# A residual store awaited by another engine, first loads ahead of a padding, and gathered rows awaited tile by tile, at the boundary of two stages

## The chip, the cores and the metric

The kernel runs on one core of one Trainium2 chip. Times are device microseconds (us) of that core; lower is better. Engines: TensorE (PE, its weight loads PEld), VectorE (DVE), ScalarE (ACT), GpSimd (POOL) and SyncE (SP), which mostly issues transfers.

## The reference

Two layers on 4 sequences of 512 tokens with 512 features, float32; each of the four blocks adds its result to the residual x:

```python
x = x + mamba_block(layernorm(x))          # state-space mixer
x = x + moe(layernorm(x))                  # this case's place
x = x + attention(layernorm(x))
x = x + low_rank_experts(layernorm(x))

def moe(x2d):                              # 2048 tokens, 32 experts, top 6, F = 352
    w, idx = top_k(softmax(x2d @ wg_router.T), 6)        # weights made to sum to one
    # each token's row goes to its six experts (at most 768 rows an expert)
    ye = (silu(xe @ w_gate[e]) * (xe @ w_up[e])) @ w_down[e]
    return sum_over_six(w * ye) + (silu(x2d @ ws_gate) * (x2d @ ws_up)) @ ws_down
```

## The kernel before

The kernel is one program of stages, each a block of per-engine instruction streams that ends in a barrier of all engines. The order inside a stage is written out by hand: engines wait on semaphores, and a semaphore counts 16 for each finished transfer and 1 for each finished instruction.

**Router stage** (lines 599 to 1006). For each sequence b it normalises x, stores the normalised rows to the DRAM tensor `xn_rows` (L689), scores and ranks the experts, scatters row numbers into the DRAM tensor `slots` (GpSimd, L705), and computes the shared expert. VectorE adds the shared expert's output to the residual `xs` in SBUF (L903), four tiles a sequence. SyncE waits for the four (L692) and stores that sequence's 512 residual rows to the DRAM tensor `x_rows` (L693), counting on `x_stored`. At the end of its stream SyncE waits for all stores of `xn` (L695) and of `x` (L696). The stage ends in the barrier at L1005; then a block of its own, `clear_semaphores` (L79 to L83), lets VectorE clear the router's semaphores one by one, between two barriers.

**Experts' stage** (`experts`, from L1009, called with the name "e"). Experts are sorted by their number of rows: nine rounds of two experts with 4 tiles of 128 rows each, then seven rounds of two with 3 tiles. A second call ("e4") treats what is longer and runs only if it is needed. In a round, q = 0 and 1 name the two experts.

- SyncE (`load_expert`, L1141) reads the expert's number (L1143), loads its list of row numbers and weights from `slots` into `idx` (L1146), then gate, up and down weights into single buffers `raw_g`, `raw_u`, `raw_d` (L1132, L1135, L1138 and L1139), each once the earlier expert's has been split. Ahead of the first expert it waits for VectorE's two paddings (`prep`, L1168): zeros in `h` (L1337) and in the last part of `raw_d` (L1338).
- GpSimd (`one_round`, L1194) takes the row numbers over (L1203) and issues one indirect gather for each tile of 128 rows from `xn_rows` into `xg` (L1205), all four counting on `xg_ld[q]`. From the second round on it also adds the outputs of the round before into `x_rows` by indirect transfers (L1188).
- ScalarE and VectorE split each weight into a high and a low part (L1234, L1297), first gate, then up, then down, and only then come to the first tile: its high part (L1240) and its low part (L1302).
- TensorE (`turn`, L1347) waits at the first tile of an expert for all its gathers, transposes the tile into one PSUM bank (L1355), which the next transpose reuses once the low part has been taken, and then multiplies (L1361 to L1363).

The quoted functions show the streams that the change touches.

Of the kernel before, what the change touches and what calls it, by code (L numbers as in the profile page):

```python
# [21 lines left out]
P = 128  # L22
SEQS, SEQ, D = 4, 512, 512
TPS = SEQ // P
# [18 lines left out]
COMMON, LONG = 4, 18  # L43
# [552 lines left out]
        clear_semaphores(nc, sems)  # L596


def router(nc, io, xs, cst, tbl, zi, order, most, scattered, dr):

    with ExitStack() as ctx:
        def sb(name, shape, dt=F32):
# [4 lines left out]
        def sem(name):  # L607
            sems.append(ctx.enter_context(nc.semaphore("r_" + name)))
            return sems[-1]
# [41 lines left out]
        w_lo_ready = [sem(f"w_lo_ready{j}") for j in range(3)]  # L651
        raw_ld = [sem(f"raw_ld{j}") for j in range(3)]
        w_ld, prep, wr_hi, wr_lo = sem("w_ld"), sem("prep"), sem("wr_hi"), sem("wr_lo")
        step, pstep, x_stored = sem("step"), sem("pstep"), sem("x_stored")
        ln_var, ln_sd, xn_ready, xn_stored = sem("ln_var"), sem("ln_sd"), sem("xn_ready"), sem("xn_stored")
        xT_ps, x_hi_ready, x_lo_ready = sem("xT_ps"), sem("x_hi_ready"), sem("x_lo_ready")
        lg_ps, lg_ready, pe_ready = sem("lg_ps"), sem("lg_ready"), sem("pe_ready")
# [17 lines left out]
        @block.sync  # L675
        def _(eng):
            eng.dma_start(w_r[:, :, :], io["w_r"].rearrange("(k p) n -> p k n", p=P)).then_inc(w_ld, 16)
            for j, n in enumerate(("ws_gate", "ws_up")):
                eng.dma_start(raw[j][:, :, :], io[n].rearrange("(k p) n -> p k n", p=P)).then_inc(raw_ld[j], 16)
            whole = FS // P  # L680

            eng.wait_ge(prep, 3)
            eng.dma_start(raw[2][:, 0:whole, :], io["ws_down"][0:whole * P, :].rearrange("(k p) n -> p k n", p=P))\
               .then_inc(raw_ld[2], 16)
            eng.dma_start(raw[2][0:FS - whole * P, whole, :], io["ws_down"][whole * P:, :]).then_inc(raw_ld[2], 16)

            with eng.Fori(0, SEQS) as b:
                eng.wait_ge(xn_ready, b * TPS + TPS)
                eng.dma_start(dr["xn"][0:TOKENS, :].rearrange("(b t p) d -> b p t d", p=P, t=TPS)[b], xn[:, :, :])\  # L689
                   .then_inc(xn_stored, 16)  # L690
                eng.wait_ge(x_stored, b * 16)
                eng.wait_ge(x_upd, b * TPS + TPS)  # L692
                eng.dma_start(dr["x"][0:TOKENS, :].rearrange("(b t p) d -> b p t d", p=P, t=TPS)[b],  # L693
                              xs[:, bass.ds(b * TPS, TPS), :]).then_inc(x_stored, 16)
            eng.wait_ge(xn_stored, 16 * SEQS)  # L695
            eng.wait_ge(x_stored, 16 * SEQS)  # L696

        @block.gpsimd
        def _(eng):
# [306 lines left out]
        clear_semaphores(nc, sems)  # L1006


def experts(nc, io, cst, zi, order, dr, name, parts, most=None, also=False):  # L1009


    with ExitStack() as ctx:
# [65 lines left out]
        ps = ctx.enter_context(nc.psum_tensor(f"{name}_ps", [P, 8, 512], F32))  # L1078
        idx_ld = [sem(f"idx_ld{i}") for i in range(2)]
        xg_ld = [sem(f"xg_ld{i}") for i in range(2)]  # L1080
        w_ld = [sem(f"w_ld{j}") for j in range(3)]
        hi_ready = [sem(f"hi_ready{j}") for j in range(3)]
        lo_ready = [sem(f"lo_ready{j}") for j in range(3)]
# [19 lines left out]
                return nullcontext()  # L1103
            return eng.If(eng.value_load(most, min_val=0, max_val=TOKENS + P) > COMMON * P)

        def rounds(eng, one_round):
            for s, (lo, hi) in enumerate(BOUNDS):
                one_round(lo, s)
                if hi - lo > 2:
                    with eng.Fori(lo + 1, hi - 1) as i:  # L1110
                        one_round(i, s)
                if hi - lo > 1:
                    one_round(hi - 1, s)

        def at_begin(i):
            return isinstance(i, int) and i == 0
# [10 lines left out]
        @block.sync  # L1127
        def _(eng):
            whole = F // P

            def load_gate(e):
                eng.dma_start(raw_g[:, :, :], io["w_gate"][e]).then_inc(w_ld[0], 16)  # L1132

            def load_up(e):
                eng.dma_start(raw_u[:, :, :], io["w_up"][e]).then_inc(w_ld[1], 16)  # L1135

            def load_down(e):
                eng.dma_start(raw_d[:, 0:whole, :], io["w_down"][e]).then_inc(w_ld[2], 16)  # L1138
                eng.dma_start(raw_d[0:F - whole * P, whole, :], io["w_rest"][e]).then_inc(w_ld[2], 16)  # L1139

            def load_expert(i, s, q):  # L1141
                c, r, first = count(i, s), i * 2 + q, parts[s][2]
                e = eng.value_load(order[0:1, bass.ds(r, 1)], min_val=0, max_val=EXPERTS - 1)  # L1143
                after(eng, xg_ld[q], half_tiles(i, s) * 16)
                after(eng, ws_ready, r - 1)
                eng.dma_start(idx[:, q, 0:c, :], dr["slots"][0:SLOTS, :].rearrange("(r p) o -> p r o", p=P)  # L1146
                              [:, bass.ds(e * CT + first, c), :], allow_slow_non_contiguous=True).then_inc(idx_ld[q], 16)
                for j, part in enumerate((load_gate, load_up, load_down)):

                    after(eng, hi_ready[j], r)  # L1150
                    after(eng, lo_ready[j], r)
                    part(e)

            def store_part(i):
                eng.wait_ge(a_lo_ready, i + 1)
                eng.dma_start(dr["w_hi"][i], a_hi[:, :].bitcast(F32)).then_inc(a_stored, 16)
                eng.dma_start(dr["w_lo"][i], a_lo[:, :].bitcast(F32)).then_inc(a_stored, 16)

            def one_round(i, s):
                for q in range(2):  # L1160
                    load_expert(i, s, q)
                if also:
                    if not at_begin(i):
                        store_part(i - 1)
                    eng.dma_start(a_raw[:, :], io["w_att"][i]).then_inc(a_ld, 16)

            with if_reached(eng):
                eng.wait_ge(prep, 2)  # L1168

                for s, (lo, hi) in enumerate(BOUNDS):  # L1170
                    for i in range(lo, hi):
                        one_round(i, s)
                if also:
                    store_part(ROUNDS - 1)
                    eng.wait_ge(a_stored, 32 * ROUNDS)

        @block.gpsimd
        def _(eng):
# [15 lines left out]
            def one_round(i, s):  # L1194
                chain = Steps(eng, pstep)
                c = count(i, s)
                for q in range(2):
                    eng.wait_ge(idx_ld[q], i * 16 + 16)
                    after(eng, xT_ps, tiles_to(i, s, q))
                    if not at_begin(i):  # L1200

                        take_rows(q, chain)
                    chain.done(eng.tensor_tensor(idxp[:, q, 0:c], idx[:, q, 0:c, 0], zi[:, 0:c], ALU.add))  # L1203
                    for k in range(c):
                        eng.indirect_dma_start(xg[:, q, k, :], None, dr["xn"],  # L1205
                                               bass.IndirectOffsetOnAxis(ap=idxp[:, q, k:k + 1], axis=0))\
                           .then_inc(xg_ld[q], 16)
                    if not at_begin(i):
                        add_rows(i - 1, s, q, chain)

                    after(eng, y_ready, tiles_to(i, s, q))
                    eng.tensor_tensor(ws[:, q, 0:c], idx[:, q, 0:c, 1].bitcast(F32), none[:, 0:c], ALU.add).then_inc(ws_ready, 1)
                chain.clear()

            with if_reached(eng):
                chain = Steps(eng, pstep)
                chain.done(eng.memset(none[:, :], 0.0))
                chain.done(eng.memset(idxp[:, :, :], 0))
                chain.clear()
                rounds(eng, one_round)  # L1220
                chain = Steps(eng, pstep)
                for q in range(2):
                    take_rows(q, chain)
                    add_rows(ROUNDS - 1, len(parts) - 1, q, chain)
                for q in range(2):
                    eng.wait_ge(y_added[q], half_tiles(ROUNDS, len(parts) - 1) * 16)
# [119 lines left out]
        def _(eng):  # L1346
            def turn(i, s, n):  # L1347
                t = tiles(i, s) + n
                r, q, c = place(i, s, n)
                if c == 0:  # L1350
                    eng.wait_ge(xg_ld[q], (half_tiles(r, s) + count(r, s)) * 16)

                after(eng, x_lo_ready, t)
                for k in range(KD):
# [1007 lines left out]
def program(nc, io):  # L2362
    with ExitStack() as ctx:
# [3 lines left out]
        zi = ctx.enter_context(nc.sbuf_tensor("zi", [P, TPS * TOP_K], U32))  # L2367
        order = ctx.enter_context(nc.sbuf_tensor("order", [1, EXPERTS], U32))
        most = ctx.enter_context(nc.sbuf_tensor("most", [1, 1], U32))
        scattered = ctx.enter_context(nc.semaphore("scattered"))  # L2370
        dr = {"xn": nc.dram_tensor("xn_rows", (TOKENS + CAP, D), F32).ap(),
              "x": nc.dram_tensor("x_rows", (TOKENS + CAP, D), F32).ap(),
              "w_hi": nc.dram_tensor("att_hi", (KVH * KD, P, ATT), F32).ap(),
              "w_lo": nc.dram_tensor("att_lo", (KVH * KD, P, ATT), F32).ap(),
              "slots": nc.dram_tensor("slots", (SLOTS + SEQ * TOP_K, 2), U32).ap()}
        mamba(nc, io, xs, cst, tbl, zi, dr)
        router(nc, io, xs, cst, tbl, zi, order, most, scattered, dr)
        experts(nc, io, cst, zi, order, dr, "e", [(LONG // 2, COMMON, 0), ((EXPERTS - LONG) // 2, COMMON - 1, 0)], also=True)

        experts(nc, io, cst, zi, order, dr, "e4", [(LONG // 2, CAP // P - COMMON, COMMON),  # L2380
                ((EXPERTS - LONG) // 2, CAP // P - COMMON + 1, COMMON - 1)], most=most[0:1, 0:1])
        attention(nc, io, xs, cst, dr)
        low_rank(nc, io, xs, cst, tbl)
# [60 lines left out]
```

## Time and profile before

| | us |
|---|---|
| median of three runs | 2884.4 |
| lowest and highest run | 2881.6, 2886.11 |
| the profiled execution | 2886.61 |
| its span, first to last instruction | 2884.5 |
| TensorE busy in the span | 2686.9 (93%) |
| VectorE, ScalarE, GpSimd busy | 1577.7, 1191.6, 790.8 |
| mean granted clock of TensorE | 0.961 |

The router's last vector addition starts at 1030.0 us, the experts' stage begins near 1039 us, and its last rows are added at 1827.0 us of the span. Times in the rows are counted from the span's start. A busy time is that of an engine's instructions; a wait is the idle time ahead of an instruction, put down to what came last.

### The profile page before, as it was taken

The page shows a single profiled execution, that of the slowest core. Times are in us where ns is not written, and L with a number is a line of the kernel's source. Part 1 is how long each engine was busy: PE and PEld are TensorE (multiplying, and loading weights), DVE is VectorE, ACT ScalarE, POOL GpSimd, SP SyncE. Part 2 cuts the span into 40 slices and gives each one's busy share as a digit, 9 for nine tenths or more (in the row PEclk, how much of TensorE's full clock was granted, in tenths as well). Part 3 has the DMA queues.
Part 4 walks back from the last instruction along what each step waited for, and adds up shares of the span by engine and source line. Part 5 has one row for each costly group of instructions (what it writes and reads, how often), then busy time and mean ns, then how long its engine had stood idle before and what let it go on. Part 6 is the DMA issues. An engine that isn't in the chain of part 4 may idle for free. (4 is left out here: it accounts for less than half of the span.)

```text
span 2884.5 us, 39331 instructions
## 1 busy us (share of the span) xinstructions
PE 2686.9 (93%) x13858; PEld 2121.5 (74%) x13858; DVE 1577.7 (55%) x2917; ACT 1191.6 (41%) x2348; POOL 790.8 (27%) x837
## 2 busy tenths in 40 slices
PE   7899999999599969999999999699999999999799
PEld 4565656656477759999999999577777787787577
DVE  5565755646544334444444555256666656666564
ACT  4333342333222224444444555255555555555331
POOL 0431414324034434444444544211111111111000
PEclk9999999999699979999999999899999999999989
DMA  5000000000200047777777887632232322221011
GB/s 214 1 1 1 1 0 0 0 0 1 76 30 30 30 160 180 210 197 180 212 190 200 236 234 212 212 123 97 103 103 89 103 89 103 90 100 59 5 40 44
DMA packets 139181, 285.11 MB, mean 99 GB/s; under 512 B 29580, under 2 KB 46732, under 8 KB 138988
## 3 DMA queue, kind: packets, MB, share of 16 engines
q1 hardware_dynamic: 108300, 219.17, 22.1%
q0 software_dynamic: 28608, 59.89, 10.3%
q10 hardware_dynamic: 2128, 4.19, 0.4%
q8 instruction: 81, 1.33, 0.2%
q14 instruction: 64, 0.52, 0.1%
HBM read 219.68 MB, written 66.88 MB: 99 GB/s over the span
## 5 line engine op out<-in xcount | busy, mean ns | idle before, releaser
L1361 PE MATMUL e_ps<-e_w_hi,e_x_hi 128*128 128x352 f32 x912 | 314.4, 345 | 0.0
L1362 PE MATMUL e_ps<-e_w_lo,e_x_hi 128*128 128x352 f32 x912 | 296.7, 325 | 0.0
L1363 PE MATMUL e_ps<-e_w_hi,e_x_lo 128*128 128x352 f32 x912 | 295.4, 324 | 0.0
L1668 ACT ACTIVATE t_pr<-t_ps,t_nb,t_rs 128x128 f32<-128x128 f32 (+3 forms) x256 | 156.8, 616 | 260.8 <-DVE t_nb L1785 260.7
L1188 POOL DMA_INDIRECT x_rows<-e_yo,e_idxa x114 | 182.7, 1603 | 32.2 <-POOL e_idxa L1187 32.2
L1919 PE MATMUL t_ps<-t_w_hi,t_x_hi 128*128 128x512 f32 (+1 forms) x512 | 181.9, 355 | 6.8 <-ACT t_qr L1633 5.4
L1979 PE MATMUL t_ps<-t_kT,t_qT 128*128 128x512 f32 (+3 forms) x512 | 177.3, 445 | 3.3 <-issue 3.3
L1240 ACT ACTIVATE e_x_hi<-e_ps 128x512 fp32r<-128x512 f32 x114 | 68.1, 598 | 267.9 <-PE e_ps L1355 267.9
L509 PE MATMUL a_ps<-a_xnT,a_w_in 128*128 128x512 f32 x384 | 174.6, 618 | 0.0
L1361 PEld LDWEIGHTS e_ps<-e_w_hi,e_x_hi 128*128 128x128 f32 x912 | 173.3, 190 | 0.0
L1921 PE MATMUL t_ps<-t_w_hi,t_x_lo 128*128 128x512 f32 (+1 forms) x512 | 173.2, 338 | 0.0
L1920 PE MATMUL t_ps<-t_w_lo,t_x_hi 128*128 128x512 f32 (+1 forms) x512 | 173.2, 338 | 0.0
L1362 PEld LDWEIGHTS e_ps<-e_w_lo,e_x_hi 128*128 128x128 f32 x912 | 172.9, 190 | 0.0
L1363 PEld LDWEIGHTS e_ps<-e_w_hi,e_x_lo 128*128 128x128 f32 x912 | 172.0, 189 | 0.0
L1307 DVE TENSOR_TENSOR e_h_lo<-e_ps,e_h_hi 128x384 fp32r<-128x384 f32 x114 | 63.6, 558 | 166.3 <-ACT e_h_hi L1255 166.3
L509 PEld LDWEIGHTS a_ps<-a_xnT,a_w_in 128*128 128x128 f32 x384 | 76.1, 199 | 95.4 <-issue 95.2
L1302 DVE TENSOR_TENSOR e_x_lo<-e_ps,e_x_hi 128x512 fp32r<-128x512 f32 x114 | 78.8, 691 | 122.8 <-ACT e_x_hi L1240 122.8
L1205 POOL DMA_INDIRECT e_xg<-xn_rows,e_idxp x114 | 131.8, 1156 | 35.4 <-issue 25.7
L1805 DVE TENSOR_TENSOR t_pT_lo<-t_ps,t_pT_hi 128x512 fp32r<-128x512 f32 (+1 forms) x176 | 112.3, 638 | 52.4 <-ACT t_pT_hi L1678 52.0
L381 DVE SCALAR_TENSOR_TENSOR a_acc<-a_raw,a_cw,a_acc 128x512 f32<-128x512 f32 x144 | 120.2, 841 | 36.5 <-ACT a_acc L286 33.1
L1582 POOL TENSOR_TENSOR t_ssq<-t_ssq,t_eps 128x4 f32<-128x4 f32 x64 | 12.7, 199 | 459.6 <-DVE t_ssq L1772 459.6
L1361 PE MATMUL e_ps<-e_w_hi,e_h_hi 128*128 128x512 f32 x342 | 134.7, 394 | 1.4 <-DVE e_h_lo L1307 1.4
(330 smaller groups left out, 6874.8 us busy)
## 6 DMA issues: line engine op xcount, KB each, us to landing
t_w_hi<-att_hi SPq DMA_DIRECT2D x32, 1024.0 KB, 5.2
t_w_lo<-att_lo SPq DMA_DIRECT2D x32, 1024.0 KB, 7.5
e_raw_g<-in_w_gate SPq DMA_DIRECT2D x32, 704.0 KB, 4.1
e_raw_u<-in_w_up SPq DMA_DIRECT2D x32, 704.0 KB, 4.1
e_raw_d<-in_w_down SPq DMA_DIRECT2D x32, 512.0 KB, 4.0
e_a_raw<-in_w_att SPq DMA_DIRECT2D x16, 640.0 KB, 10.5
att_hi<-e_a_hi SPq DMA_DIRECT2D x16, 640.0 KB, 6.4
att_lo<-e_a_lo SPq DMA_DIRECT2D x16, 640.0 KB, 8.5
```

The costliest lines, as they stand in the source:

```text
L381: ins = eng.scalar_tensor_tensor(acc[:, m % 2, :], raw[:, m % 2, k:k + SEQ], cw[:, m, k:k + 1], acc[:, m % 2, :], ALU.mult, ALU.add)
L509: mm = eng.matmul(ps[:, 2 + m % 4, :], w_in[:, k, c0:c0 + P], xnT[:, k, :], start=(k == 0), stop=(k == KD - 1))
L1188: eng.indirect_dma_start(dr["x"], bass.IndirectOffsetOnAxis(ap=idxa[:, q, c:c + 1], axis=0), yo[:, q, c, :], None, compute_op=ALU.add).the ...
L1205: eng.indirect_dma_start(xg[:, q, k, :], None, dr["xn"], bass.IndirectOffsetOnAxis(ap=idxp[:, q, k:k + 1], axis=0))\
L1361: eng.matmul(out, hi, w_hi[w][:, q, k, :], start=(k == 0), stop=False)
L1362: eng.matmul(out, hi, w_lo[w][:, q, k, :], start=False, stop=False)
L1363: mm = eng.matmul(out, lo, w_hi[w][:, q, k, :], start=False, stop=(k == ks - 1))
L1668: ins = eng.activation(pr[:, (g * NU + u) % PRS, k * w:(k + 1) * w], ps[:, (g * NU + u) % 2, k * w:(k + 1) * w], ACT.Exp, bias=nb[:, c:c + 1],
L1919: eng.matmul(out, xh, wh, start=(k == 0), stop=False)
L1920: eng.matmul(out, xh, wl, start=False, stop=False)
L1921: mm = eng.matmul(out, xl, wh, start=False, stop=(k == ks - 1))
L1979: eng.matmul(ps[:, bank, k * w:(k + 1) * w], qT[:, par, h, chunk(i)], kT[:, par, 0:w], start=True, stop=False)
```

## The change

Three edits at this boundary. The wait for the residual's store leaves the router's stream on SyncE; its semaphore, now `kept`, outlives the router's stage, and GpSimd waits for it in the experts' stage after its first round, ahead of the first add into `x_rows`. The wait for the two paddings moves from the head of SyncE's stream to the place ahead of the first expert's `raw_d`. The first expert's gathers each count on a semaphore of their own (`first_ld`), and TensorE waits for each before it transposes that tile; SyncE waits for all four before it loads the third expert's list. The counts on `xg_ld[0]` are lowered by the four landings that no longer count there.

```diff
@@ router
-                eng.wait_ge(x_stored, b * 16)
+                eng.wait_ge(kept, b * 16)
                 eng.wait_ge(x_upd, b * TPS + TPS)
                 eng.dma_start(dr["x"][0:TOKENS, :].rearrange("(b t p) d -> b p t d", p=P, t=TPS)[b],
-                              xs[:, bass.ds(b * TPS, TPS), :]).then_inc(x_stored, 16)
+                              xs[:, bass.ds(b * TPS, TPS), :]).then_inc(kept, 16)
             eng.wait_ge(xn_stored, 16 * SEQS)
-            eng.wait_ge(x_stored, 16 * SEQS)
@@ experts
+        first_ld = [sem(f"first_ld{c}") for c in range(parts[0][1])] if also else None
...
-        def rounds(eng, one_round):
+        def rounds(eng, one_round, begun=False):
             for s, (lo, hi) in enumerate(BOUNDS):
-                one_round(lo, s)
+                if s > 0 or not begun:
+                    one_round(lo, s)
...
+        def skipped(q):
+            return parts[0][1] if also and q == 0 else 0
@@ experts, SyncE
-                after(eng, xg_ld[q], half_tiles(i, s) * 16)
+                after(eng, xg_ld[q], (half_tiles(i, s) - skipped(q)) * 16)
+                if also and r == 2:
+                    for ld in first_ld:
+                        eng.wait_ge(ld, 16)
...
                 for j, part in enumerate((load_gate, load_up, load_down)):
+                    if r == 0 and j == 2:
+                        eng.wait_ge(prep, 2)
...
             with if_reached(eng):
-                eng.wait_ge(prep, 2)
@@ experts, GpSimd
+                        first = also and at_begin(i) and q == 0
                         eng.indirect_dma_start(xg[:, q, k, :], None, dr["xn"],
                                                bass.IndirectOffsetOnAxis(ap=idxp[:, q, k:k + 1], axis=0))\
-                           .then_inc(xg_ld[q], 16)
+                           .then_inc(first_ld[k] if first else xg_ld[q], 16)
...
-                rounds(eng, one_round)
+                one_round(0, 0)
+
+                eng.wait_ge(kept, 16 * SEQS)
+                rounds(eng, one_round, begun=True)
@@ experts, TensorE
-                if c == 0:
-                    eng.wait_ge(xg_ld[q], (half_tiles(r, s) + count(r, s)) * 16)
+                if also and isinstance(r, int) and r == 0 and q == 0:
+                    eng.wait_ge(first_ld[c], 16)
+                elif c == 0:
+                    eng.wait_ge(xg_ld[q], (half_tiles(r, s) + count(r, s) - skipped(q)) * 16)
```

## Rows read from the trace of the kernel before

**Rows 1.** TensorE's waits, 1050 to 1840: engine line waited for: us, times, longest
```profile
PE e_ps L1355 <- DMA e_xg<-xn_rows,e_idxp: 23.0, 1, 23.0
...
PE e_ps L1355 <- DVE e_x_lo L1302: 1.4, 1, 1.4
```

**Rows 2.** Timeline: start us, us, engine, line, op, names [idle before <-releaser]
```profile
1030.03 0.69 DVE L903 TENSOR_TENSOR xs<-xs,r_ps 128x512 f32<-128x512 f32 x1 [3.91 <-PE r_ps L989]
1030.95 0.38 SPq L693 DMA_DIRECT2D x_rows<-xs  x1
...
1039.43 0.48 DVE L1338 MEMSET e_raw_d<- 128x512 f32 x1
1040.95 0.40 SPq L1146 DMA_DIRECT2D e_idx<-slots  x1
...
1043.08 0.39 SPq L1139 DMA_DIRECT2D e_raw_d<-in_w_rest  x1
1043.41 1.01 POOL L1205 DMA_INDIRECT e_xg<-xn_rows,e_idxp  x1 [0.28 <-POOL e_idxp L1203]
...
1051.44 1.48 ACT L1234 ACTIVATE e_w_hi<-e_raw_d 128x1536 fp32r<-128x1536 f32 x1 [2.46 <-DMA e_raw_d<-in_w_rest]
...
1052.96 1.80 DVE L1297 TENSOR_TENSOR e_w_lo<-e_raw_d,e_w_hi 128x1536 fp32r<-128x1536 f32 x1 [2.32 <-ACT e_w_hi L1234]
...
1052.98 1.12 PE L1355 MATMUL e_ps<-cst,e_xg 128*128 128x128 f32 x4 [22.98 <-DMA e_xg<-xn_rows,e_idxp]
...
1054.76 0.69 DVE L1302 TENSOR_TENSOR e_x_lo<-e_ps,e_x_hi 128x512 fp32r<-128x512 f32 x1
...
1055.51 1.12 PE L1355 MATMUL e_ps<-cst,e_xg 128*128 128x128 f32 x4 [1.41 <-DVE e_x_lo L1302]
...
1069.98 0.20 POOL L1192 TENSOR_TENSOR e_idxs<-e_idxp,zi 128x4 uint32<-128x4 uint32 x1 [11.68 <-PE e_ps L1355]
```

**Rows 3.** SyncE's waits over the span, columns as in rows 1
```profile
SPq L79 <- PEq L79: 8.9, 2, 5.5
...
SPq L696 <- DMA x_rows<-xs: 3.7, 1, 3.7
...
SPq L1143 <- DVE e_raw_d L1338: 0.8, 1, 0.8
```

**Rows 4.** Line 693, the residual's four stores: issue to landing
```profile
DMA to landing us min/median/max: 4.3/4.4/4.6
```

**Rows 5.** Line 1005, the router's barrier: ns min/median/max, first and last start
```profile
L1005 POOLq DRAIN  x1: 8012/8012/8012, 1021.5 to 1021.5; - x1
L1005 PEldq DRAIN  x1: 4682/4682/4682, 1025.4 to 1025.4; - x1
L1005 DVEq DRAIN  x1: 622/622/622, 1030.1 to 1030.1; - x1
...
L1005 SPq DRAIN  x1: 7/7/7, 1035.5 to 1035.5; - x1
```

**Rows 6.** Line 1420, the barrier ahead of the low-rank stage, same columns
```profile
L1420 SPq DRAIN  x1: 122/122/122, 2648.4 to 2648.4; - x1
```

**Rows 7.** Line 1543 from 2647 to 2649, SyncE's two loads ahead of that drain
```profile
DMA to landing us min/median/max: 5.7/6.8/8.0
```

**Rows 8.** Line 83, VectorE's clearing of semaphores, columns as in rows 5
```profile
L83 DVEq EVENT_SEMAPHORE_RANGE_CLEAR  x97: 54/54/54, 749.3 to 1038.8; - x97
```

**Rows 9.** Line 1205 from 1043 to 1048, the first expert's four gathers
```profile
DMA to landing us min/median/max: 5.7/6.3/6.7
```

**Rows 10.** Stretches: length, busy PE, PEld, DVE, ACT, POOL, granted clock, DMA, GB/s
```profile
756.00:770.00 14.00, 7.96 (x36) 7.08 (x36) 10.23 (x20) 7.78 (x8) 0.00 (x0) 0.50 0.99 350
1010.00:1013.40 3.40, 3.38 (x9) 2.64 (x10) 3.26 (x5) 0.00 (x0) 2.49 (x4) 0.54 0.02 1
1055.50:1061.40 5.90, 5.89 (x21) 5.90 (x22) 0.69 (x1) 1.82 (x3) 2.18 (x4) 0.50 0.98 311
```

**Rows 11.** Line 1146 from 1040 to 1042, the first list of rows
```profile
DMA to landing us min/median/max: 1.9/1.9/1.9
```

More of the change, by code:

```diff
@@ L596, in mamba, with router @@
         clear_semaphores(nc, sems)
-def router(nc, io, xs, cst, tbl, zi, order, most, scattered, dr):
+def router(nc, io, xs, cst, tbl, zi, order, most, scattered, kept, dr):
     with ExitStack() as ctx:
@@ L653, in router @@
         w_ld, prep, wr_hi, wr_lo = sem("w_ld"), sem("prep"), sem("wr_hi"), sem("wr_lo")
-        step, pstep, x_stored = sem("step"), sem("pstep"), sem("x_stored")
+        step, pstep = sem("step"), sem("pstep")
         ln_var, ln_sd, xn_ready, xn_stored = sem("ln_var"), sem("ln_sd"), sem("xn_ready"), sem("xn_stored")
@@ L1006, in router, with experts @@
         clear_semaphores(nc, sems)
-def experts(nc, io, cst, zi, order, dr, name, parts, most=None, also=False):
+def experts(nc, io, cst, zi, order, kept, dr, name, parts, most=None, also=False):
     with ExitStack() as ctx:
@@ L2369, in program @@
         most = ctx.enter_context(nc.sbuf_tensor("most", [1, 1], U32))
-        scattered = ctx.enter_context(nc.semaphore("scattered"))
+        scattered, kept = ctx.enter_context(nc.semaphore("scattered")), ctx.enter_context(nc.semaphore("kept"))
         dr = {"xn": nc.dram_tensor("xn_rows", (TOKENS + CAP, D), F32).ap(),
@@ L2376, in program @@
         mamba(nc, io, xs, cst, tbl, zi, dr)
-        router(nc, io, xs, cst, tbl, zi, order, most, scattered, dr)
-        experts(nc, io, cst, zi, order, dr, "e", [(LONG // 2, COMMON, 0), ((EXPERTS - LONG) // 2, COMMON - 1, 0)], also=True)
-        experts(nc, io, cst, zi, order, dr, "e4", [(LONG // 2, CAP // P - COMMON, COMMON),
+        router(nc, io, xs, cst, tbl, zi, order, most, scattered, kept, dr)
+        experts(nc, io, cst, zi, order, kept, dr, "e", [(LONG // 2, COMMON, 0), ((EXPERTS - LONG) // 2, COMMON - 1, 0)], also=True)
+        experts(nc, io, cst, zi, order, kept, dr, "e4", [(LONG // 2, CAP // P - COMMON, COMMON),
                 ((EXPERTS - LONG) // 2, CAP // P - COMMON + 1, COMMON - 1)], most=most[0:1, 0:1])
```

## The prediction

> **What bounds the kernel now.** I began with the stage that the change touches, and in it with the list of TensorE's waits. Over the whole stage (1050 to 1840) two of any size stand at its very start, 23.0 us for the gathered rows and 1.4 us for the low part of the first tile [rows 1]; one more as short comes at its very end. In between nothing but TensorE's own work sets the pace, so a microsecond taken off the start is a microsecond off the end, and what follows (the stage's end barrier, attention, low rank) moves as a block. The question is how much earlier the first dense matmul comes.
>
> The start in order of time [rows 2]. VectorE adds the last tile of the router's output at 1030.03; SyncE issues the store of that sequence's residual at 1030.95 and waits for it. Then two barriers with VectorE's clearing of the router's semaphores between them; then VectorE pads raw_d (from 1039.43, for 0.48) and SyncE, which waited for that, issues the first expert's row list at 1040.95. GpSimd gathers from 1043.41, the weights land, ScalarE takes the high part of raw_d at 1051.44, VectorE the low part at 1052.96. TensorE transposes tile 0 at 1052.98, ScalarE takes its high part, VectorE its low part at 1054.76, TensorE transposes tile 1 at 1055.51, and dense work starts there. SyncE's own waits give the stalls: 3.7 us for the store, 0.8 us for the padding, and 8.9 us at the two clearings of the program [rows 3].
>
> **Part 1, the residual store.** Removed: SyncE's wait of 3.7 us [rows 3]. The store lands 4.3 us after its issue [rows 4], at 1030.95 + 4.3 = 1035.25, and SyncE's drain at the barrier comes at 1035.5 [rows 5]; without the wait it comes at 1035.5 - 3.7 = 1031.8. What is late next? The other engines' drains end at 1021.5 + 8.0 = 1029.5 (GpSimd), 1025.4 + 4.7 = 1030.1 (TensorE) and 1030.1 + 0.6 = 1030.8 (VectorE) [rows 5], all ahead of 1031.8; SyncE stays last and the whole 3.7 us goes. Does the drain itself hold for a store in flight? The nearest row is SyncE's drain ahead of the low-rank stage at 2648.4: it took 122 ns [rows 6] while the two loads issued just ahead of it landed 5.7 and 8.0 us after their issue [rows 7]. So I take nothing for it; the other end is the full 3.7 us. One semaphore fewer is cleared: 97 clears run in the program [rows 8] in 8.9 us of barrier wait [rows 3], 0.09 us each.
>
> Added: the same wait on GpSimd, after its first round and ahead of its second. By 1035.25 the store is in, and in the new time GpSimd gets there past 1050, some 15 us later. Queued behind the wait are the copy of the row numbers, the next gathers and all the adds into x_rows; in the kernel before the first of them waited 11.68 us for TensorE anyway (the row at 1069.98) [rows 2]. Its cost is nothing; that cover ends only if the store took more than 15 us longer.
>
> **Part 2, the padding.** SyncE's wait of 0.8 us at the stage's start goes [rows 3], and the row list, the gate and the up weights go out that much earlier. The wait now stands ahead of raw_d; queued behind it are the two raw_d loads and everything of the second expert. The padding ends at 1039.91, 0.8 us after SyncE leaves the barrier, and the list goes out 1.04 us after SyncE is let go (1039.91 to 1040.95) [rows 2]; so the padding is done before even the list is out, the moved wait is met when SyncE comes to it behind the two other loads, and raw_d moves by 0.8 us as well. GpSimd follows the row list, so gathers and weights shift together and compete for the DMA engines as before. 0.8 us, all on the path; the low end is 0, if the gathers or the weights were held by something else.
>
> **Part 3, tile by tile.** The four gathers are issued from 1043.41 and land 5.7 to 6.7 us after their issue [rows 2, 9]. The first can be in at 1043.41 + 6.7 = 1050.1, where TensorE now waits until 1052.98 for the fourth: 2.9 us on that wait. But ScalarE has raw_d's high part ahead of the tile's (from 1051.44 for 1.48, so to 1052.92), and VectorE has raw_d's low part ahead of the tile's, from 1052.96 for 1.80, so to 1054.76: exactly when the tile's low part starts now [rows 2]. The second transpose needs that low part, and the dense matmuls follow it. So I take 0 for this part; the high end is 2.9 us, should VectorE's order not bind. The added waits: TensorE waits on a semaphore per tile in the first half round; tiles 1 to 3 land by 1052.98 in the time of before, ahead of their transposes from 1055.51 on. SyncE waits on the four semaphores ahead of the third expert's row list, where before it waited on one for the same landings; behind it are loads that the stage takes far later. The waits inside the loops count four landings fewer, and TensorE waits at none of them now [rows 1].
>
> **The clock.** Dense work starts at the granted 1.2 GHz, after an idle stretch of over 20 us, and stays there for 5.9 us (1055.5 to 1061.4, share 0.50) [rows 10]. After a short pause in the router the low level held for only some 3.4 us of dense work (1010.0 to 1013.4, share 0.54) [rows 10]. The idle stretch shrinks by a fifth only, so I take the same 5.9 us; if it were 3.4 the time would gain another 2.5 / 2 = 1.2 us, and I allow as much for a longer one.
>
> **The sum.** 3.7 + 0.1 + 0.8 + 0 = 4.6 us. The profiled execution took 2886.6 us for a span of 2884.5, so 2.1 us lie around it; it would become 2882.0. Against the median of the runs shown, 2884.4, it stands 2.2 us high (they go from 2881.6 to 2886.1), so I take the difference from the median: 2879.8, 0.16% faster. About 0.2% (5.8 us, so 2878.6) is what a measurement of this kernel can tell from no change, and the forecast lies just inside.
>
> **A rule on the new overlap.** The store lands at 1035.25; the row list, 4.6 us earlier, goes out at 1036.3, 1.0 us later, and lands 1.9 us after that [rows 2, 11]. The Trainium skill (DMA: Bandwidth & Descriptors, section Queues, rings and completion order) states that a DMA's semaphore increment lands only after every earlier write of that DMA engine, across its queues. By that rule an unfinished store would hold the row list's semaphore; by the rows here there is nothing left to hold, and the sum stays.
>
> **The rivals.**
> 1. *The stall only moves* (chance 0.08). The drain or the barrier holds for the store after all. Then only parts 2 and the one clear are left, 0.9 us: 2883.5. For it: no row shows a drain with a store to memory in flight. Against: the 122 ns of the drain with loads in flight.
> 2. *The store's tail delays the row list* (0.06). With the store as slow as the slowest landing of this start, 8.3 us (1043.08 to 1051.4 for raw_d's rest [rows 2]), it would be in at 1039.3 instead of 1035.25, and a list held by it would be 1.0 us late against 1036.3 + 1.9 = 1038.2: 2880.8. Against: its four landings take 4.3 to 4.6 us [rows 4].
> 3. *Tile-wise rows count* (0.07). The tile's parts aren't held by raw_d's, and 2.9 us more go: 2876.9. Against: both engines run in program order.
> 4. *Slower: the clock stays low* (0.06). Tile 0's transposes now run alone and TensorE idles again until the low part is there. In the router's first stretch (756 to 770) TensorE, busy for 7.96 of 14 us in pieces, had a share of 0.50 throughout [rows 10]. Should the first 20 us of the experts' stage stay at 1.2 GHz in the same way, (20 - 5.9) / 2 = 7.0 us are lost, less the 4.6: 2886.8. It is slower than before once the low stretch outlasts 5.9 + 2 x 4.6 = 15 us. Against: the dense work behind the second transpose is as dense as before (5.89 of 5.90 us).
>
> **How the numbers follow.** The forecast has 0.70, with its own range of 2877.0 to 2882.2 (the clock's 1.2 us either way and the spread of the runs). 0.03 are left for what I don't see. The range, 2876.6 to 2883.5, takes in rivals 1 to 3 and leaves out rival 4. Faster by over 0.2%: a third of the forecast's share (0.23), rival 3 (0.06) and a bit for the unseen: 0.30. Slower by over 0.2% (above 2890.2) needs a low stretch of 5.9 + 2 x (4.6 + 5.8) = 26.7 us, half of rival 4, and a bit for the unseen: 0.04. Within: 0.66.
>
> **What would show it.** In the profile after: SyncE's row at the router's last wait is gone, and its drain at that barrier stands about 0.8 us behind the store's issue; the row list goes out some 5.4 us after the store's issue instead of 10.0. If the drain comes over 4 us behind the store, rival 1 holds. If TensorE's first transposes come early and the second ones still right behind raw_d's low part on VectorE, part 3 is worth nothing as said; a second transpose ahead of that is rival 3. The second transpose comes 25.5 us after the last tile's add now (1055.51 - 1030.03) and should come 20.9 after. The clock's share in the first 20 us of dense work decides on rival 4. I am wrong as a whole if TensorE has new waits later in the stage, above all for the gathers behind GpSimd's new wait.

## The result and the profile after

| us | before | after |
|---|---|---|
| median of 20 runs each | 2889.31 | 2883.77 |
| lowest and highest run | 2881.6, 2895.7 | 2879.18, 2888.2 |
| ratio of the times, 95% interval | | 0.9983 (0.9977 to 0.999) |
| profiled execution | 2886.61 | 2879.18 |
| its span | 2884.5 | 2877.1 |

The change makes the kernel 0.17% faster (0.10% to 0.23%); the forecast was 0.16%. The time, 2883.77, lies 4.0 us above the forecast and 0.3 us above the range, because the base was low: the three runs shown of before were the 1st, 4th and 6th fastest of the 20, and their median lies 4.9 us below that of the 20. So the saving came close to the forecast, and the level from which it was taken did not hold.

The start of the experts' stage after the change, in the timeline (columns as in rows 2):

```profile
1027.73 0.69 DVE L902 TENSOR_TENSOR xs<-xs,r_ps 128x512 f32<-128x512 f32 x1 [3.91 <-PE r_ps L988]
1028.65 0.38 SPq L693 DMA_DIRECT2D x_rows<-xs  x1
...
1033.29 0.48 DVE L1351 MEMSET e_raw_d<- 128x512 f32 x1
1034.01 0.40 SPq L1154 DMA_DIRECT2D e_idx<-slots  x1
...
1036.56 1.01 POOL L1215 DMA_INDIRECT e_xg<-xn_rows,e_idxp  x1 [0.28 <-POOL e_idxp L1212]
...
1043.52 1.12 PE L1370 MATMUL e_ps<-cst,e_xg 128*128 128x128 f32 x4 [15.83 <-DMA e_xg<-xn_rows,e_idxp]
...
1044.76 1.48 ACT L1247 ACTIVATE e_w_hi<-e_raw_d 128x1536 fp32r<-128x1536 f32 x1 [2.72 <-DMA e_raw_d<-in_w_rest]
...
1046.15 0.58 ACT L1253 ACTIVATE e_x_hi<-e_ps 128x512 fp32r<-128x512 f32 x1
1046.28 1.76 DVE L1310 TENSOR_TENSOR e_w_lo<-e_raw_d,e_w_hi 128x1536 fp32r<-128x1536 f32 x1 [2.58 <-ACT e_w_hi L1247]
...
1047.95 0.68 DVE L1315 TENSOR_TENSOR e_x_lo<-e_ps,e_x_hi 128x512 fp32r<-128x512 f32 x1
...
1048.78 1.09 PE L1370 MATMUL e_ps<-cst,e_xg 128*128 128x128 f32 x4 [4.15 <-DVE e_x_lo L1315]
...
1062.12 0.20 POOL L1201 TENSOR_TENSOR e_idxs<-e_idxp,zi 128x4 uint32<-128x4 uint32 x1 [10.53 <-PE e_ps L1370]
```

Counted from the store's issue, so that the router drops out, the row list goes out at 5.36 us (10.00 before [rows 2]) and the second transposes, behind which dense work starts, come at 20.13 (24.56). The first transposes come at 14.87 (22.03), but the second ones still stand right behind raw_d's low part and the tile's low part on VectorE: 7.2 us were won in the first place and 4.4 in the second.

SyncE's waits after, of the rows that answer to [rows 3]: the store and the padding have none.

```profile
SPq L79 <- PEq L79: 8.8, 2, 5.5
...
SPq L1004 <- PEq L1004: 0.2, 1, 0.2
```

The barrier's drains after (columns as in rows 5), and the store itself (the line's issue to landing):

```profile
L1004 POOLq DRAIN  x1: 8014/8014/8014, 1019.2 to 1019.2; - x1
L1004 PEldq DRAIN  x1: 4683/4683/4683, 1023.1 to 1023.1; - x1
L1004 DVEq DRAIN  x1: 626/626/626, 1027.8 to 1027.8; - x1
...
L1004 SPq DRAIN  x1: 7/7/7, 1029.4 to 1029.4; - x1
...
DMA to landing us min/median/max: 4.2/4.4/4.6
```

SyncE's drain stands 0.75 us behind the store's issue and takes 7 ns, while the store needs at least 4.2 us: the drain doesn't hold for it.

TensorE's waits after, 1040 to 1835 (as rows 1): the start, split in two, and the same short one at the end. Nothing waits for the gathers behind GpSimd's new wait.

```profile
PE e_ps L1370 <- DMA e_xg<-xn_rows,e_idxp: 15.8, 1, 15.8
PE e_ps L1370 <- DVE e_x_lo L1315: 4.1, 1, 4.1
PE e_ps L1376 <- DVE e_h_lo L1320: 1.4, 1, 1.4
```

The clock after, behind the second transposes (stretches, columns as in rows 10): 3.5 us at 1.2 GHz where before it was 6.0 (5.9 of them in [rows 10]), and then 2.4 GHz.

```profile
1048.80:1052.30 3.50, 3.50 (x13) 3.50 (x14) 0.69 (x1) 0.60 (x1) 2.16 (x4) 0.50 0.99 323
1052.40:1054.40 2.00, 2.00 (x14) 2.00 (x13) 0.00 (x0) 1.39 (x2) 0.00 (x0) 1.00 1.02 363
```

The stage's end moved as a block. The last down-projections of the stage, as one line's group shows them, before (columns as in rows 5):

```profile
L1361 PE MATMUL e_ps<-e_w_hi,e_h_hi x342: 390/393/497, 1067.2 to 1824.9; 128*128 128x512 f32 x171
```

and the same group after:

```profile
L1376 PE MATMUL e_ps<-e_w_hi,e_h_hi x342: 390/393/505, 1059.3 to 1817.0; 128*128 128x512 f32 x171
```

From the store's issue that is 1824.9 - 1030.95 = 793.95 us before and 1817.0 - 1028.65 = 788.35 after: 5.6 us. The two spans differ by 7.4 us: 2.3 lie ahead of the store, 5.6 in this stage, attention takes about 2 more and the low-rank stage 1.6 less. Of these only the 5.6 lie where the change is.

### The profile page after: what moved, and what is told of

Same layout as the page of the kernel before. It is cut to its first block and busy times, and to the rows that moved or that the text cites. A ratio compares the mean times of both kernels' runs of the same rounds, so it can differ in the third digit from the quotient of the medians.

```text
span 2877.1 us, 39333 instructions
## 1 busy us (share of the span) xinstructions
PE 2682.2 (93%) x13858; PEld 2116.7 (74%) x13858; DVE 1577.2 (55%) x2917; ACT 1192.5 (41%) x2348; POOL 793.0 (28%) x837
## 5 line engine op out<-in xcount | busy, mean ns | idle before, releaser
L1215 POOL DMA_INDIRECT e_xg<-xn_rows,e_idxp x114 | 133.8, 1173 | 34.4 <-issue 24.7
```

The costliest lines, as they stand in the source:

```text
L1215: eng.indirect_dma_start(xg[:, q, k, :], None, dr["xn"], bass.IndirectOffsetOnAxis(ap=idxp[:, q, k:k + 1], axis=0))\
```

## The experiments

The expectations of e1 to e4 count only what the second transposes gain. The traces added the clock: the stage gains what the second transposes gain, plus half of what the stretch at 1.2 GHz gets shorter. Rivals: the drain holds for the store; tile-wise rows bring something by themselves; the shorter stretch is chance. In this table every run's one profile stands once, in us from the issue of the residual's last store, read from each timeline (to 0.1 us) and from stretches of the granted clock. "Low" is the time at 1.2 GHz from the second transposes to the rise; "stage" is the end of the stage's last matmul; "worked out" is the shift of the second transposes plus half the shift of "low", to be set against the stage's gain.

| kernel | row list | first transposes | second | low | stage | gain | worked out |
|---|---|---|---|---|---|---|---|
| before | 10.0 | 22.0 | 24.6 | 6.0 | 794.8 | | |
| after | 5.4 | 14.9 | 20.1 | 3.5 | 789.3 | 5.6 | 5.6 |
| e1, store alone | 6.2 | 18.4 | 20.9 | 2.8 | 789.7 | 5.1 | 5.3 |
| e2, padding alone | 9.2 | 21.2 | 23.7 | 3.4 | 792.8 | 2.0 | 2.1 |
| e3, tile by tile alone | 10.0 | 19.4 | 24.8 | 5.7 | 794.9 | -0.1 | -0.1 |
| e4, without tile by tile | 5.4 | 18.0 | 20.5 | 3.2 | 789.5 | 5.3 | 5.4 |
| e5, after again | 5.4 | 14.9 | 19.9 | 3.8 | 789.1 | 5.7 | 5.8 |
| e6, tile's parts first | 5.4 | 14.7 | 17.3 | 3.0 | 786.2 | 8.6 | 8.8 |
| e7, the same, four awaited | 5.4 | 17.5 | 20.0 | 3.7 | 789.2 | 5.6 | 5.7 |
| e8, e6 with 14 matmuls | 5.4 | 19.3 | 21.4 | 0 | 788.9 | 5.9 | 6.2 |
| e9, e6 with 8 matmuls | 5.4 | 15.2 | 17.3 | 2.9 | 786.2 | 8.7 | 8.8 |
| e10, e6 again | 5.4 | 15.0 | 17.6 | 6.1 | 787.9 | 7.0 | 6.9 |
| e11, after with 8 matmuls | 5.4 | 14.8 | 20.2 | 3.5 | 789.3 | 5.5 | 5.6 |
| e12, after again | 5.4 | 15.0 | 20.3 | 3.4 | 789.3 | 5.5 | 5.6 |

In all thirteen the worked-out gain is within 0.3 us of the stage's.

The sum of "second" and "low" tells when the rise to 2.4 GHz came. It came at only four places: 20.2 us behind the store in e6 and e9, 23.6 to 23.7 in after, e1, e4, e5, e7, e10, e11 and e12, 27.1 in e2, and 30.5 in before and e3 (e8's dense work ran at 2.4 GHz from its start). The places are in the order of the second transposes: those at 17.3 us had the first, those from 17.6 to 20.9 the second, those at 23.7 the third, those at 24.6 and 24.8 the last. So in these profiles the rise moved in jumps and not with the start of the work, and the changed kernel's shorter stretch is not chance: its three profiles, and those of e4, e7 and e11, whose second transposes come within 0.3 us of them, have the same rise. Why it comes at these places stays open.

**The parts one by one (e1 to e3), and the first two together (e4).** e1 makes the first edit alone:

```diff
-            eng.wait_ge(x_stored, 16 * SEQS)
...
-                rounds(eng, one_round)
+                one_round(0, 0)
+
+                eng.wait_ge(kept, 16 * SEQS)
+                rounds(eng, one_round, begun=True)
```

> Only the store's wait is moved from SyncE to GpSimd; the padding's wait and the common wait for four gathers stay. Measure: from the issue of the last residual store to TensorE's second transpose, 24.6 us before (1030.95 to 1055.51). My theory: 3.7 us for the wait and 0.1 for the clear, so 20.7 us, and the time is 3.8 us shorter (ratio 0.9987). Rival (the drain or the barrier holds for the store): 24.5 us and no change. Rival (store's tail delays the row list): between 20.7 and 21.7 us with the list landing later than 1.9 us after its issue.

Measured: 2883.03 us beside 2887.36 of before, 0.9984 (0.9975 to 0.9993; here and below the ratio of the times and its 95% interval). The second transposes came 24.56 - 20.88 = 3.7 us earlier. Timeline of e1:

```profile
1028.46 0.38 SPq L693 DMA_DIRECT2D x_rows<-xs  x1
...
1034.62 0.40 SPq L1146 DMA_DIRECT2D e_idx<-slots  x1
...
1049.34 1.11 PE L1358 MATMUL e_ps<-cst,e_xg 128*128 128x128 f32 x4 [1.41 <-DVE e_x_lo L1305]
```

The list goes out 6.16 us behind the store instead of 10.00: the wait, and the 0.1 us of the one clear. The whole stall goes and nothing takes its place; the list lands 1.9 us after its issue, as before, so the store doesn't delay it.

e2 makes the second edit alone:

```diff
                 for j, part in enumerate((load_gate, load_up, load_down)):
+                    if r == 0 and j == 2:
+                        eng.wait_ge(prep, 2)
...
-                eng.wait_ge(prep, 2)
```

> Only the padding's wait is moved, ahead of the first raw_d. My theory: 0.8 us on the path, 24.6 becomes 23.8 us from the store's issue to the second transpose; the time falls by 0.8 us, too little to be told from no change. Rival (what follows was held by something else): 24.6 us.

Measured: 2886.79 us, 0.9998 (0.9989 to 1.0007); the second transposes came 0.8 us earlier, as worked out. In the profile the stage gained 2.0, the rest by the clock; the time can't tell that from nothing.

e3 makes the third edit alone:

```diff
-                           .then_inc(xg_ld[q], 16)
+                           .then_inc(first_ld[k] if first else xg_ld[q], 16)
...
-                if c == 0:
+                if also and isinstance(r, int) and r == 0 and q == 0:
+                    eng.wait_ge(first_ld[c], 16)
+                elif c == 0:
```

> Only the first expert's gathers are awaited one by one. My theory: the first transposes come 2.8 us earlier (19.2 us after the store's issue instead of 22.0) but the second ones stay at 24.6 us, right behind raw_d's low part on VectorE, and the time doesn't change (ratio 1.000). Rival (tile-wise rows count): the second transposes come at 21.7 us and the time falls by 2.9 us (0.9990). Rival (clock stays low as TensorE's first work is in pieces): the stretch at 1.2 GHz after the second transposes is longer than 6 us, and the time rises.

Measured: 2888.33 us, 0.9999 (0.9989 to 1.0008). Timeline of e3:

```profile
1031.10 0.38 SPq L693 DMA_DIRECT2D x_rows<-xs  x1
...
1050.52 1.11 PE L1365 MATMUL e_ps<-cst,e_xg 128*128 128x128 f32 x4 [20.38 <-DMA e_xg<-xn_rows,e_idxp]
...
1053.40 1.76 DVE L1305 TENSOR_TENSOR e_w_lo<-e_raw_d,e_w_hi 128x1536 fp32r<-128x1536 f32 x1 [2.49 <-ACT e_w_hi L1242]
...
1055.08 0.68 DVE L1310 TENSOR_TENSOR e_x_lo<-e_ps,e_x_hi 128x512 fp32r<-128x512 f32 x1
...
1055.91 1.08 PE L1365 MATMUL e_ps<-cst,e_xg 128*128 128x128 f32 x4 [4.28 <-DVE e_x_lo L1310]
```

The first transposes come 2.6 us earlier than before; the tile's low part on VectorE is still queued behind raw_d's, and the second transposes come no earlier. This is the cover that the prediction named. The stretch at 1.2 GHz, 5.7 us, did not get longer by tile 0's transposes alone.

e4 is e1's and e2's edits together, the change without its third part.

> The change without its third part: store and padding together, the four gathers awaited at once. My theory: as the whole change, 20.0 us from the store's issue to the second transposes (20.1 in the profile of the changed kernel) and 4.6 us off the time (ratio 0.9984). Rival (the third part carries a share of the gain): 21 us or more, and a ratio nearer to 1 than 0.9983 by that share.

Measured: 2882.99 us, 0.9981 (0.9972 to 0.999). Timeline of e4:

```profile
1029.09 0.38 SPq L693 DMA_DIRECT2D x_rows<-xs  x1
...
1047.09 1.11 PE L1358 MATMUL e_ps<-cst,e_xg 128*128 128x128 f32 x4 [18.96 <-DMA e_xg<-xn_rows,e_idxp]
...
1048.87 0.69 DVE L1305 TENSOR_TENSOR e_x_lo<-e_ps,e_x_hi 128x512 fp32r<-128x512 f32 x1 [0.37 <-ACT e_x_hi L1243]
...
1049.61 1.11 PE L1358 MATMUL e_ps<-cst,e_xg 128*128 128x128 f32 x4 [1.41 <-DVE e_x_lo L1305]
```

Here VectorE idles 0.37 us for the tile's high part: the fourth gather, not raw_d, comes last. Against before, raw_d's high part starts 4.4 us earlier (1051.44 - 1030.95 = 20.5 behind the store, 16.1 here), but the first transposes only 4.0 (22.0 and 18.0): they start 6.3 us after the fourth gather's issue, where before it was 5.7. So the two parts together bring 4.0 us at the second transposes and not the 3.7 + 0.8 that they bring alone, and beside them the third is worth 0.3 to 0.7 us (20.5 here; 19.9, 20.1 and 20.3 with it). That is read from one profile of e4, and the three with it lie 0.4 apart; in the time e4 can't be told from the changed kernel. And the clock's gain is no property of one part: the stage gains 5.1 in e1 and 2.0 in e2, but 5.3 with both. Each part alone moved the rise (30.5 to 23.7 by e1, to 27.1 by e2), and both together moved it no further than e1.

**The order that hides the third part (e5 to e7).** e5 is the changed kernel again, beside e6, which puts the tile's parts ahead of raw_d's on ScalarE, and in the same way on VectorE:

```diff
-                for j in range(3):
+                for j in range(2):
                     split(j, 0, 0, 0)
                 x_high(0, 0)
+                split(2, 0, 0, 0)
```

e7 has that order with all four gathers awaited (built on e4).

> The changed kernel once more, beside the kernel before on this chip. My theory: the difference of the two is the same 4.6 us (ratio 0.9984) while the level of both moves with the chip and the run by several us: the three runs that my forecast stood on (2881.6 to 2886.1) were only low ones. Rival (the three runs were the true level and something in the changed kernel costs 4 us that the difference hides): the kernel before comes again at 2884 and the changed one at 2880 or less.

> The changed kernel, with ScalarE and VectorE taking the first tile's high and low part ahead of raw_d's instead of behind it. My theory (program order on these two engines was what hid the third part): the second transposes come 17.4 us after the store's issue instead of 20.1, and the time falls by another 2.7 us against the changed kernel (ratio to before 0.9974). Rival (something else holds the second transposes, as the rows of tile 1 or the weights): they stay at 20 us, and the time doesn't change against the changed kernel. Third case (raw_d's parts, now later, stall the first down projection): TensorE gets a new wait at its first multiplication with raw_d's parts and the gain is given back.

> The same order on ScalarE and VectorE, but without the third part: all four gathers awaited at once. My theory: the first transposes come only with the fourth gather, about 17.4 us after the store's issue, and the second ones 2.5 us behind, 19.9 us: no gain from the order alone. Rival (the order alone brings the gain, not the tile-wise wait): 17.4 us as in the run with both.

Measured, beside 2887.91 of before: e5 2881.96, 0.9977 (0.9968 to 0.9986); e6 2880.13, 0.9976 (0.9967 to 0.9985); e7 2883.59, 0.9981 (0.9972 to 0.999). Timeline of e6:

```profile
1033.15 0.38 SPq L693 DMA_DIRECT2D x_rows<-xs  x1
...
1047.84 1.11 PE L1372 MATMUL e_ps<-cst,e_xg 128*128 128x128 f32 x4 [15.64 <-DMA e_xg<-xn_rows,e_idxp]
...
1049.62 0.69 DVE L1316 TENSOR_TENSOR e_x_lo<-e_ps,e_x_hi 128x512 fp32r<-128x512 f32 x1 [1.40 <-ACT e_x_hi L1253]
...
1050.46 1.09 PE L1372 MATMUL e_ps<-cst,e_xg 128*128 128x128 f32 x4 [1.50 <-DVE e_x_lo L1316]
1050.99 1.76 DVE L1311 TENSOR_TENSOR e_w_lo<-e_raw_d,e_w_hi 128x1536 fp32r<-128x1536 f32 x1 [0.68 <-ACT e_w_hi L1247]
```

Now the tile's low part runs ahead of raw_d's, and raw_d's parts, now later, stall nothing: TensorE's waits in the stage are 15.6, 1.5 and 1.4 us, and no new one. With this order the tile-wise wait is worth 20.0 - 17.3 = 2.7 us (e7 against e6), beside the high end of 2.9 that the prediction gave; in the old order it is worth 0.3 to 0.7. The order without the tile-wise wait brings 0.5 us (e7 against e4).

**Is the short stretch at 1.2 GHz a cost that can be taken away (e8, e9, e11)?** These keep TensorE at work ahead of the first transposes, on constants, with products that are thrown away: 14 matmuls ahead of e6's order (e8), 8 (e9), and 8 on the changed kernel (e11).

```diff
             with if_reached(eng):
+                if also:
+                    for _ in range(14):
+                        eng.matmul(ps[:, 7, :], cst[:, 3, :], cst[:, 0:4, :], start=True, stop=True)
                 turn(0, 0, 0)
```

> As the kernel with the tile ahead of raw_d, and TensorE multiplies constants into an unused PSUM bank (14 matmuls of 512 columns) while it would idle ahead of its first transposes; these products are thrown away. My theory: dense work then starts at the granted 2.4 GHz instead of passing 3.4 to 5.9 us at 1.2 GHz, which is worth 1.7 to 2.9 us, in the same 17.4 us to the second transposes. Rival (the level falls again in the pieces of the first tile, or the added work delays the first transposes): the stretch at 1.2 GHz stays or the second transposes come later, and nothing is won.

> The kernel with the tile ahead of raw_d again, with 8 instead of 14 matmuls on constants ahead of TensorE's first transposes (products thrown away). The 14 took 15.0 us and held the first transposes back to 19.3 us after the store's issue, where the rows are in at 14.8, but the dense work then ran at 2.4 GHz from its start. My theory: 8 take about 10 us and end before the rows are in, so the second transposes come at 17.4 us and dense work runs at 2.4 GHz at once: another (20.25 - 17.3) / 2 = 1.5 us against the kernel without them, some 4 us against the changed kernel. Rival (the level falls again while TensorE waits for the first tile): a stretch at 1.2 GHz of 3 us or more behind the second transposes, and no gain.

> The changed kernel with the 8 matmuls on constants and nothing else: the clock's term alone. Second transposes at 20.0 us as in the changed kernel. My theory: the 3.5 to 3.8 us that its dense work spends at 1.2 GHz go, worth 1.8 us in the stage. Rival (TensorE idles for some 4 us between the first and the second transposes here, and the level falls): the stretch at 1.2 GHz stays and nothing is won.

Measured: e8 2880.93 us, 0.9977 (0.9968 to 0.9986), beside 2887.91; e9 2880.41, 0.9978 (0.9969 to 0.9987), and e11 2881.3, 0.9981 (0.9972 to 0.999), beside 2887.22. The matmuls themselves in e8's timeline, where each of the 14 has two records:

```profile
1035.60 15.03 PE L1428 MATMUL e_ps<-cst 128*128 128x512 f32 x28 [5.38 <-PEq L79]
```

and stretches of the clock in e8 (columns as in rows 10):

```profile
1036.00:1041.00 5.00, 5.00 (x7) 1.90 (x7) 0.30 (x1) 0.00 (x0) 1.82 (x3) 0.50 0.63 183
1042.00:1050.00 8.00, 8.00 (x20) 3.49 (x19) 3.25 (x2) 2.49 (x2) 3.85 (x6) 1.00 1.04 365
1052.60:1058.00 5.40, 5.40 (x37) 5.38 (x38) 3.19 (x4) 3.27 (x5) 2.29 (x2) 1.00 0.69 201
```

The level rises while the constants run and stays up: no dense work at 1.2 GHz is left. But 14 take 15.0 us and end 4.7 us after the first rows can be used (19.5 behind the store, beside 14.8 in e11), so the second transposes come at 21.4 instead of 17.3, and more is lost than the clock gives. 8 take 9.9 us and hold up nothing to speak of, and the level is up when they end. The next stretches of e9:

```profile
1044.00:1050.00 6.00, 4.60 (x14) 1.86 (x12) 3.25 (x2) 3.02 (x3) 4.52 (x4) 1.00 1.03 345
1051.00:1053.80 2.80, 2.80 (x11) 2.80 (x12) 2.29 (x2) 1.07 (x2) 2.50 (x2) 0.50 0.98 385
```

and of e11:

```profile
1041.00:1047.00 6.00, 4.46 (x13) 1.75 (x11) 3.25 (x2) 3.10 (x3) 2.77 (x3) 1.00 1.05 354
1050.70:1054.10 3.40, 3.40 (x13) 3.40 (x14) 0.69 (x1) 0.60 (x1) 2.16 (x4) 0.50 0.92 302
```

The level falls again 16.8 us behind the store in both, with TensorE doing only the first tile's transposes and idling in between, and the dense work has 2.9 and 3.5 us at 1.2 GHz as without the constants. Nothing is won.

**Two kernels again (e10 is e6, e12 is the changed kernel).**

> The kernel with the tile ahead of raw_d once more, to measure it against the changed kernel on one chip: 17.3 us to the second transposes, and about 3 us off the changed kernel's time. Rival (what the stage gains is lost in what follows, as its attention stage took 3.5 us longer in the profile than the changed kernel's): no more than 1 us.

> The changed kernel beside the three others and the kernel before on one chip: 20.0 us to the second transposes, 5.6 us less than before in the experts' stage up to TensorE's last matmul, and 5 to 6 us off the time (ratio 0.998). Rival (only the 4.4 us to the second transposes count): 4.4 us, ratio 0.9985.

Measured, beside 2887.22: e10 2878.6, 0.9974 (0.9965 to 0.9983); e12 2883.22, 0.9981 (0.9972 to 0.999). e10 was expected some 3 us below the changed kernel and lies 4.6 below it; e6 lies 1.8 below e5, where 2.7 were expected. For e12 the time can't tell the 5.6 us of the theory from the 4.4 of the rival, but the stage's end, 5.5 us earlier, can. The mean of the 22 runs of both groups is 2882.1 for the changed kernel and 2880.3 for the one with the tile's parts first. That is 1.8 us, with a 95% interval of about 0.1 to 3.4. So the latter is likely the better kernel of the two, and its medians lie 7.8 and 8.6 us below those of before (2887.91 - 2880.13, 2887.22 - 2878.6). Stretch of the clock behind e10's second transposes:

```profile
1047.10:1053.10 6.00, 6.00 (x22) 6.00 (x23) 2.36 (x2) 2.46 (x4) 4.89 (x5) 0.50 0.89 341
```

and behind e12's:

```profile
1051.20:1054.50 3.30, 3.30 (x13) 3.30 (x14) 0.69 (x1) 0.60 (x1) 2.13 (x4) 0.50 0.90 299
```

e6 and e10 are one kernel: its second transposes came 0.3 us later in e10, its rise 3.4 us later (the next of the four places), and its stage ended 1.7 us later. The changed kernel had 3.5, 3.8 and 3.4 us at the low level in its three profiles.

## Why the prediction was right and where it was wrong

**Part 1, right by itself.** 3.7 us and 0.1 for the clear were forecast, and e1 measures 3.7 at the second transposes. Rival 1 falls with the drain of 7 ns, 0.75 us behind the store. The cover of GpSimd's wait held: its first copy for the adds still waits 10.53 us for TensorE (11.68 before).

**Part 2, right by itself.** 0.8 us forecast, 0.8 measured in e2. Together with part 1 the two brought 4.0 us (e4) and not 4.6: "gathers and weights shift together" missed, as raw_d's high part came 4.4 us earlier and the first transposes only 4.0. Why the fourth gather lagged is open, and one profile shows it.

**Part 3, nearly right.** Forecast 0; e3 shows 0 alone, for the reason given, VectorE's order. Beside parts 1 and 2 it is 0.3 to 0.7 us, because there the fourth gather holds the tile's low part longer than raw_d's low part does; the prediction moved gathers and weights as one block and missed that. Its high end, "2.9 us, should VectorE's order not bind", is e6 and e7: 2.7. Rival 3 is out for this kernel.

**The clock, mis-sized.** "so I take the same 5.9 us" failed: it was 3.4 to 3.8 us in every profile of the changed kernel, which gives 1.1 to 1.3 us more, the gain that the prediction had named as possible ("another 2.5 / 2 = 1.2 us"). Its reason, an idle stretch "by a fifth" shorter, is not what the traces show: the rise came at one of four places, and a second transpose 0.3 us later (e6, e10) was enough for 3.4 us. Rival 4, a clock that stays low, has the opposite sign; tile 0's transposes ahead of a second idle stretch didn't lengthen the low one.

**The rule on the overlap and rival 2.** The list goes out 5.36 us behind the store's issue, whose landing takes at most 4.6, so 0.76 us or more after it is in. The overlap on which the Trainium skill's rule (DMA: Bandwidth & Descriptors, section Queues, rings and completion order) would bear never arises, and no run here shows it. Rival 2 is out for the same reason.

**The sum.** 4.6 us forecast; with the clock's 1.2 it would have been 5.8. Measured: 5.5 as the difference of the two medians (4.9 by the ratio 0.9983), 5.95 and 4.0 in e5 and e12. In the profile the second transposes came 21.05 us after the last tile's add, beside the 20.9 forecast. That the parts add up so well is in part luck: what parts 1 and 2 lack together, part 3 nearly made up.

**The level, wrong.** The step that failed is "so I take the difference from the median: 2879.8". Three runs that go from 2881.6 to 2886.1 don't fix a level: 20 runs give 2889.31, and 33 beside each group of experiments 2887.36, 2887.91 and 2887.22. The sum taken from the profiled execution gave 2882.0 in the prediction's own working; from 2889.31 it is 2884.7, 0.9 us from the result. The range allowed for both ends of the change and for the "spread of the runs" as if the base stood in its middle. Its upper end came from rival 1 counted from the same base, and no rival was that the base is low.

What makes single runs of one kernel differ is open, but the traces show where they differ. In the profiles of before, after, e5 and e12, the store goes out between 1028.65 and 1033.28, and TensorE's longest wait at the start of attention goes from 20.7 to 24.7 us. TensorE's longest wait there in before (columns as in rows 1):

```profile
PE t_ps L1913 <- DVE t_xn L1750: 22.5, 3, 20.7
```

and in e12:

```profile
PE t_ps L1928 <- DVE t_xn L1765: 26.3, 3, 24.7
```

The code up to the store and that of attention is the same in all of them. e6 and e10, one kernel, show it best: their spans are 2883.4 and 2876.2 us, the store goes out at 1033.15 and 1029.50, and the wait is 24.6 and 20.8 us. The wait goes with the landing of attention's first loads of the residual, here in e6 and then in e10 (names, engine, operation, count, KB each, median us from issue to landing):

```profile
xs<-x_rows ACTq DMA_DIRECT2D x4, 256.0 KB, 8.3
xs<-x_rows ACTq DMA_DIRECT2D x4, 256.0 KB, 5.1
```

Over all fourteen profiles that landing goes from 5.1 to 8.9 us and the wait, in nearly the same order, from 20.7 to 25.1. Why the loads differ was not tried.

## What to carry to other kernels

Follow the stall to the instruction at which the dense work starts, through every engine's program order: seven microseconds at the first transposes were four at the second, because another engine came to the tile only after a weight. Where a wait is split into finer ones, look for such an order and change it with the wait. A difference can be forecast to a microsecond from one profile while its level isn't known to four: take the base and its spread from all the runs there are, and where these are few, widen the range for the base itself.

## What the runs showed that was not expected

- After an idle start the dense work's time at 1.2 GHz went from 2.8 to 6.1 us over the profiles of all kernels but e8; for one kernel (e6, e10) it was 3.0 and 6.1, with its start only 0.3 us apart. The rise came at one of four times behind the store, whatever the start in between. So a start moved by 0.8 us (e2) gained 2.0 in the stage, one moved by 3.7 (e1) gained 5.1, and both together only 5.3.
- The higher level is lost again: in e9 and e11 it was up from 10.0 to 16.8 us behind the store, and fell while TensorE did the first tile's transposes and idled around them.
- SyncE's drain takes 7 ns with a store in flight that lands over 3 us later.
- TensorE's wait at the start of attention differs by 3.8 us between two profiles of one kernel (e6, e10), where the whole change brings 5.5.
